# Expert tiles in reverse order, with counted waits for the last six additions

## The diff under test

Tile j now stands for what was tile 70 - j, so the padding comes first and the weights of expert E - 1 - e lie in slot e. The additions of the scan's last chunk stand behind tile 64 instead of 65. The last six tiles (65 to 70) are weighed into six buffers of their own, which lie in a part of `bc` that is no longer read by then. Tile 65 waits as before until all additions ahead of it have landed; each of 66 to 70 waits for a count that VectorE makes on the chip from the expert table and GpSimd reads into a register: all additions ahead of the first of the last six tiles, or, where the expert changes within the six, all ahead of that change.

```diff
+        backwards = w3[:, 7040:7040 + FTP]
+        need = sb("need", [1, FT - UNITS - 2], I32)
+        ye_last = bc[:, 0, 1, :, :].rearrange("p n c -> p (n c)")
...
-        LAST_SCANS = UNITS + 1
+        LAST_SCANS = UNITS
+        FREE = LAST_SCANS + 1
...
+        def weighed(j):
+            return ye[j % YE] if j < FREE else ye_last[:, D * (j - FREE):D * (j - FREE) + D]
...
-                             src[e].rearrange("(k p) h -> p k h", p=P)).then_inc(...)
+                             src[E - 1 - e].rearrange("(k p) h -> p k h", p=P)).then_inc(...)
...
+            po.iota(backwards, [[-1, FTP]], base=FT - 1, channel_multiplier=0, allow_small_or_imprecise_dtypes=True).then_inc(S["pool_const"], 1)
...
-            def add_expert(j):
+            def add_expert(j, others=None):
                 po.wait_ge(S["ye_done"], j + 2)
-                po.wait_ge(S["added"], landed_expert(j) - 16)
+                if others is None:
+                    po.wait_ge(S["added"], landed_expert(j) - 16)
+                else:
+                    po.wait_ge(S["added"], others)
+                    apart(po)
                 po.indirect_dma_start(out[:, :], bass.IndirectOffsetOnAxis(ap=tab.bitcast(U32)[:, j, 0:1], axis=0),
-                                      ye[j % YE], None, compute_op=ALU.add).then_inc(S["added"], 16)
+                                      weighed(j), None, compute_op=ALU.add).then_inc(S["added"], 16)
...
-            for j in range(UNITS - 1, FT):
+            for j in range(UNITS - 1, FREE):
                 if j + XR < FT:
                     gather(j + XR)
                 add_expert(j)
-                if j == LAST_SCANS:
-                    for n in range(TPC):
-                        add_scan(NCH - 1, n, landed_expert(j))
+            for n in range(TPC):
+                add_scan(NCH - 1, n, landed_expert(LAST_SCANS))
+            add_expert(FREE)
+            for j in range(FREE + 1, FT):
+                k = j - FREE - 1
+                add_expert(j, po.value_load(need[0:1, k:k + 1], min_val=landed_expert(FREE) - 16, max_val=landed_expert(FT - 1)))
...
                 ac.wait_ge(S["w2_done"], j + 1)
-                if j >= YE:
+                if j >= FREE:
+                    ac.wait_ge(S["hc_done"], G * (NCH - 1))
+                    ac.wait_ge(S["hd_done"], len(SHARED) * (NCH - 1))
+                elif j >= YE:
                     ac.wait_ge(S["added"], landed_expert(j - YE))
...
-                ve.tensor_tensor(oh_b[g % HOT][:, :, 1, :], iota128[:, 0:FTP].rearrange("p (o j) -> p o j", o=1).to_broadcast(shape),
+                ve.tensor_tensor(oh_b[g % HOT][:, :, 1, :], backwards.rearrange("p (o j) -> p o j", o=1).to_broadcast(shape),
...
                 link(ve.tensor_tensor(ge[:, :, 0:last], jt..., ct...,
-                                      ALU.is_ge))
+                                      ALU.is_lt))          # jt now counts down from FT - 1
                 link(ve.tensor_reduce(etf, ge[:, :, 0:last], AX, ALU.add))
+                tail = slice(FREE + 1, FT)
+                link(ve.tensor_tensor(over_e, etf[:, tail], etf[:, FREE:FT - 1], ALU.not_equal))
+                link(ve.tensor_scalar(need_f, jt[:, tail], -16.0, float(landed_expert(FREE) - 16 + 16 * (FT - 1 - FREE)), ALU.mult, ALU.add))
+                link(ve.tensor_tensor(over_e, over_e, need_f, ALU.mult))
+                link(ve.tensor_tensor_scan(need_f, ones[0:1, 0:FT - FREE - 1], over_e, float(landed_expert(FREE) - 16), ALU.mult, ALU.max))
+                ve.tensor_copy(need[:, :], need_f)
                 ve.tensor_copy(etab[:, :], etf).then_inc(S["etab_ready"], 1)
```

More of the change, by code:

```diff
@@ L190, in program @@
         etf = cut(FTP, 1)
+        over_e = cut(FT - UNITS - 2, 1)
+        need_f = cut(FT - UNITS - 2, 1)
         lo2 = cut(BATCH * NB, NB).rearrange("p (b k) -> p b k", b=BATCH)
@@ L294, in load_up @@
                 sp.dma_start(w[:, e * KC * H:(e + 1) * KC * H].rearrange("p (k h) -> p k h", k=KC),
-                             src[e].rearrange("(k p) h -> p k h", p=P)).then_inc(S["w1_in" if w is w1 else f"w_in{e}"], 16)
+                             src[E - 1 - e].rearrange("(k p) h -> p k h", p=P)).then_inc(S["w1_in" if w is w1 else f"w_in{e}"], 16)
             acc_v = out[0:TOK, :].rearrange("(q j p) d -> q p j d", p=P, j=TPC)
@@ L351, in load_down @@
                 sp.dma_start(w2[:, e * HC * D:(e + 1) * HC * D].rearrange("p (k d) -> p k d", k=HC),
-                             w2_in[e].rearrange("(k p) d -> p k d", p=P)).then_inc(S[f"w_in{e}"], 16)
+                             w2_in[E - 1 - e].rearrange("(k p) d -> p k d", p=P)).then_inc(S[f"w_in{e}"], 16)
             def count_landed(e):
@@ L442, in _ @@
             po.iota(km8, [[1, NB]], base=-NB, channel_multiplier=0, allow_small_or_imprecise_dtypes=True).then_inc(S["pool_const"], 1)
-            po.iota(jt, [[1, FTP]], base=0, channel_multiplier=0, allow_small_or_imprecise_dtypes=True).then_inc(S["pool_const"], 1)
+            po.iota(jt, [[-1, FTP]], base=FT - 1, channel_multiplier=0, allow_small_or_imprecise_dtypes=True).then_inc(S["pool_const"], 1)
             po.iota(c512, [[CH, NCH]], base=0, channel_multiplier=0, allow_small_or_imprecise_dtypes=True).then_inc(S["pool_const"], 1)
@@ L723, in evac_y @@
                     ac.wait_ge(S["dd_put01"], 16 * NCH // 2)
-                ac.activation(ye[j % YE], py[:, 0:D], ACT.Copy, scale=tab[:, j, 1:2]).then_inc(S["ye_done"], 1)
+                ac.activation(weighed(j), py[:, 0:D], ACT.Copy, scale=tab[:, j, 1:2]).then_inc(S["ye_done"], 1)
             ac.sem_inc(S["ye_done"], 1)
@@ L849, in _ @@
             ve.wait_ge(S["ln_back"], 1)
-            ve.wait_ge(S["pool_const"], 10)
+            ve.wait_ge(S["pool_const"], 11)
             link(ve.tensor_copy(lg, pb[:, :].rearrange("p (t c) -> p t c", c=DG)[:, :, 0:2 * NB]))
@@ L1037, in expert_table @@
                 link(ve.tensor_tensor(ge[:, :, 0:last], jt.rearrange("p (j o) -> p j o", o=1).to_broadcast([1, FTP, last]),
-                                      ct[0:1, 0:last].rearrange("p (o k) -> p o k", o=1).to_broadcast([1, FTP, last]), ALU.is_ge))
+                                      ct[0:1, 0:last].rearrange("p (o k) -> p o k", o=1).to_broadcast([1, FTP, last]), ALU.is_lt))
                 link(ve.tensor_reduce(etf, ge[:, :, 0:last], AX, ALU.add))
+                tail = slice(FREE + 1, FT)
[4 more added lines that the diff above has]
+                ve.tensor_copy(need[:, :], need_f)
                 ve.tensor_copy(etab[:, :], etf).then_inc(S["etab_ready"], 1)
```

## What the kernel has to compute

```python
xn = _layernorm(x)                         # x: 2 x 2048 x 256, so 4096 tokens of 256
x = x + scan_branch(xn, ...) + ffn(xn, ...)

def ffn(x, w_gate, w1, w3, w2):            # 8 experts, H = 512, the best 2 for each token
    top_logits, sel = jax.lax.top_k(xt @ w_gate, 2)
    probs = softmax(top_logits)
    h = silu(einsum('td,edh->eth', xt, w1)) * einsum('td,edh->eth', xt, w3)
    y = einsum('eth,ehd->etd', h, w2)
    out = einsum('ktd,tk->td', y[sel.T, t_idx[None, :], :], probs)

def scan_branch(x, ...):                   # tokens sorted by cluster in each batch, then
    h = exp(delta * A) * h + delta * u * B #   a selective scan with 16 states per channel,
    y = sum(h * C) + D * u                 #   and back to the tokens' own order
```

## Where the time went without the edit

| | us |
|---|---|
| median of 3 runs | 773.03 (772.92 to 775.65) |
| the profiled execution | 772.58 |
| its span in the profile | 770.8 |
| PE busy | 640.6 (83%) |
| DVE busy | 653.6 (85%) |
| ACT busy | 508.0 (66%) |
| POOL busy | 564.1 (73%) |

### One profiled run, no edit

How to read it: one execution, slowest core, us unless ns; L and a number is a source line. 1 busy time by engine, 2 the same in 40 slices (tenths; PEclk the granted TensorE clock), 3 DMA queues, 4 the chain that set the end, 5 groups by cost and what they waited for, 6 DMA issues and landing times.

```text
span 770.8 us, 14138 instructions
## 1 busy us (share of the span) xinstructions
PE 640.6 (83%) x4602; PEld 415.4 (54%) x4602; DVE 653.6 (85%) x874; ACT 508.0 (66%) x979; POOL 564.1 (73%) x371
## 2 busy tenths in 40 slices
PE   2742987877999989999998999999989999999980
PEld 1422855444665556566555655655555565556550
DVE  4858867988899999999999999999999999995100
ACT  1322675976777777777777877877777777773320
POOL 3627830258578889988988898897789899988542
PEclk9965998898999999999999999999999999999995
DMA  7992589898735754675475457555656655442331
GB/s 205 363 327 89 162 256 376 313 288 246 176 83 111 172 128 97 144 178 104 111 170 132 97 137 167 106 125 138 134 112 139 151 116 104 87 79 36 49 42 20
DMA packets 66277, 116.99 MB, mean 152 GB/s; under 512 B 12104, under 2 KB 46496, under 8 KB 64160
## 3 DMA queue, kind: packets, MB, share of 16 engines
q1 hardware_dynamic: 44048, 88.78, 39.5%
q0 software_dynamic: 19824, 27.16, 20.6%
q10 hardware_dynamic: 2336, 0.15, 0.2%
HBM read 80.78 MB, written 35.27 MB: 151 GB/s over the span
## 4 chain that ended last, share of the span: by engine, by line
DVE 53%; POOL 13%; DMA 11%; issue 10%; PE 5%; SPq 3%; ACT 2%; DVEq 0%; POOLq 0%; ACTq 0%
DVE ring L1018 28%; DVE pb L1009 16%; POOL xs_d L449 5%; DMA out_dram<-pool,tab 4%; DVE pb L1018 4%; POOL ring L493 3%; DVE ring L1031 2%; DMA ring<-in_L_attn_x_dram 2%; POOL out_dram L480 2%; DMA w2x<-in_L_ffn_w_dram 2%; POOL w2x L456 1%; DMA out_dram<-late,ids 1%; POOL pool L473 1%; SPq L340 1%; DMA xs_d<-w2x,pos_a 1%
## 5 line engine op out<-in xcount | busy, mean ns | idle before, releaser
L493 POOL TENSOR_TENSOR ring<-ring,bc 128x1024 f32<-128x1024 f32 (+1 forms) x127 | 272.5, 2165 | 26.8 <-DVE state L1026 16.0
L1018 DVE TENSOR_TENSOR_SCAN ring<-ring,state,pb 128x512 f32<-128x512 f32 x225 | 277.4, 1269 | 4.5
L640 ACT ACTIVATE ring<-late,aneg 128x512 f32<-128x512 f32 x256 | 164.5, 727 | 6.8 <-DMA late<-dd_d 6.7
L1009 DVE TENSOR_TENSOR pb<-fb,bc 128x1024 f32<-128x1024 f32 x128 | 157.3, 1229 | 4.5 <-ACT fb L651 2.3
L480 POOL DMA_INDIRECT out_dram<-pool,tab x71 | 112.8, 1588 | 48.1 <-DMA out_dram<-late,ids 17.9
L1260 PE MATMUL fb<-w,pool 128*128 x284 | 134.9, 598 | 3.3 <-DVE pool L1058 3.3
L1260 PE MATMUL fa<-w,pool 128*128 x284 | 135.5, 600 | 2.2 <-ACT pool L674 2.2
L1284 PE MATMUL py<-w2x,pool 128*128 x568 | 135.0, 381 | 0.0
L473 POOL DMA_INDIRECT pool<-xn_d,tab x71 | 72.2, 1017 | 63.1 <-DVE ids L970 31.5
L1284 PEld LDWEIGHTS py<-w2x,pool 128*128 128x128 f32 x568 | 103.0, 192 | 11.2
L1260 PEld LDWEIGHTS fb<-w,pool 128*128 128x128 f32 x284 | 54.4, 192 | 57.1 <-issue 55.4
(11 more groups left out here) (220 smaller groups left out, 831.1 us busy)
## 6 DMA issues: line engine op xcount, KB each, us to landing
late<-dd_d SPq DMA_DIRECT2D x256, 128.0 KB
bc<-bc_d SPq DMA_DIRECT2D x64, 256.0 KB, 5.1
w<-in_L_ffn_w_dram SPq DMA_DIRECT2D x16, 512.0 KB, 9.0
ring<-in_L_attn_x_dram SPq DMA_DIRECT2D x8, 512.0 KB, 4.4
out_dram<-ring SPq DMA_DIRECT2D x8, 512.0 KB, 7.2
xn_d<-w2x SPq DMA_DIRECT2D x8, 512.0 KB, 8.0
dd_d<-pool SPq DMA_DIRECT2D x8, 512.0 KB, 5.4
w2x<-in_L_ffn_w_dram SPq DMA_DIRECT2D x8, 512.0 KB, 11.4
```

The source lines that it names most:

```text
L493: return po.tensor_tensor(r, r, bc[:, u // G % 2, 1, states, :].rearrange("p n c -> p (n c)"), ALU.mult)
L640: ins = ac.activation(ring[:, u % RING, n, :], dd[:, u % 2, 0, :], ACT.Exp, scale=aneg[:, NH * g + n:NH * g + n + 1])
L1009: ve.tensor_tensor(pb[:, :].rearrange("p (n c) -> p n c", n=2), pd[:, :].rearrange("p (o c) -> p o c", o=1).to_broadcast([P, 2, CH]), bc[: ...
L1018: ve.tensor_tensor_scan(b if n == NH - 1 and shared(u) else r, r, b, state[:, NH * g + n:NH * g + n + 1], ALU.mult, ALU.add).then_inc(S["s ...
```

## Measured

Faster: a run takes 1.5% less time than it did.

| | before | after |
|---|---|---|
| median | 774.34 us (4 runs, 772.92 to 778.66) | 762.30 us (4 runs, 760.07 to 763.28) |
| the profiled execution | 772.58 us | 760.07 us |
| its span in the profile | 770.8 us | 758.3 us |
| PE busy | 640.6 us (83%) | 639.9 us (84%) |
| DVE busy | 653.6 us (85%) | 654.0 us (86%) |

The ratio of the times is 0.9845, with a 95% interval of 0.9808 to 0.9882: the changed kernel is faster by 9.1 to 14.9 us of 774.34. The engines' busy times are the same within 1 us; what went is waiting. Ratios and their intervals are of runs within 1.5% of the fastest run of their kernel.

The account below looks back on a forecast made before the run. The prediction took the queue of row additions, each waiting for the one before to land, to set the end, not TensorE or VectorE; 773.0 less 10.6 gives 762.4 us, range 759.8 to 766.0.

Parts of the forecast that it names:

- The last additions leave at the cost of an issue: End of the kernel: 66 and 67 leave behind 65 at about 2 us each, with the read of the count.
- The reversed order puts six tiles of one expert at the end: Last tiles: with about a thousand slots per expert, six of one expert end the order; 66 to 70 need no wait.
- The scan's additions move up by 4.5 us, and 65 leaves at 738.9: Behind addition 64, landing at about 728.1: scan's additions go 4.5 us earlier, land at about 738.2; 65 leaves at 738.9.
- The strongest rival: Last additions slow each other in flight, or counts cost as much as landings: about 761.7 again, 775 us; no own chance.
- the products set the pace: After 66 and 67: copy for 69 could start at about 747.2, that for 70 at about 750.5 instead of 751.86.
- The last addition leaves about 0.6 us after its copy begins: Very end: copy for 70 could start at about 750.5, the last addition leaves at about 751.1 instead of 761.71.
- The sum for the end: Last additions: the last one leaves at about 751.1 instead of 761.71, 10.6 us earlier.
- The operations added to the expert table cost nothing: Expert table: five short operations added while the chain stands on the scatter of the sorted rows; nothing counted for them.

## Looking back

### Why the prediction was right, and where it was off

The kernel before ended in a chain of additions to the output: the last ones left one every 4.5 us, because each waited for the landing of the one before (3.8 us) and then 0.7 us for its issue, while ScalarE's copy of the last tile's product had ended 9.4 us before the last addition left (752.33 and 761.71). The prediction named this queue as what sets the end, and that was right. The main cause of the 12.0 us gained (774.34 to 762.30, ratio 0.9845, interval 0.9808 to 0.9882) is that the last five additions no longer wait for each other's landing: with the wait for every earlier landing put back and everything else of the change kept, the kernel took 773.90 us, ratio 1.0009 (0.9976 to 1.0042) to the kernel before, and the time from the addition of tile 65 to that of tile 70 grew from 12.12 to 22.49 us.

Step by step (an addition or a copy is named by its tile):

- The last additions leave at the cost of an issue, about 2 us each. Right: 1.86 us for 66 to 68, of which 1.55 is the instruction and 0.30 issue, with the count read from memory and, in another kernel, with a constant in its place alike.
- The reversed order puts six tiles of one expert at the end. Right with these inputs: each of 66 to 70 left 1.86 to 3.39 us after the one ahead of it, before that one had landed (3.7 us at least).
- The scan's additions move up by 4.5 us, and 65 leaves at 738.9, which is 35.93 us after VectorE's last product for the scan began. Off by 0.93: it left after 36.86, mostly because 64 itself left 0.78 us later than before, counted from that product (22.16 and 21.38 us). It cost nothing, as 69 and 70 waited for their copies.
- The strongest rival was that additions in flight together slow each other. They did not: the six, mostly two at a time in flight, landed 3.7 to 3.9 us after their issue, median 3.8, as the last five of the kernel before (3.5 to 3.9, median 3.8) did one at a time.
- Then the products set the pace, and the copies for 69 and 70 no longer wait for a landing. Right: in the chain of waits only TensorE and ScalarE stand between 712.84 and 748.14, and the last copy begins 47.68 us after VectorE's last product for the scan, where 750.5 less 702.97, or 47.53, was forecast.
- The last addition leaves about 0.6 us after its copy begins. Off: it left 1.30 us after. That is the term of the sum that was mis-sized. In the kernel with a constant in place of the count, and without the semaphore increment behind the wait, it was 0.75 us, so the counted wait and that step are on the path of the last addition for 0.55 us. The prediction had nothing for them there.
- The sum for the end was 10.6 us; measured between the two traces it is 9.76 us. The difference of about 0.85 is the 0.70 just named and 0.15 of the copy.
- The operations added to the expert table cost nothing. Nothing speaks against it: five operations of 0.15 to 0.16 us stand there, and the chain passes through the scatter of the sorted rows at that time, until 105.06 plus 8.82 us.
- The reversed order was given no term of its own. It moves nothing that could be shown: alone it gave a ratio of 0.9967 (0.9926 to 1.0009), and scan unit 8 began at 227.38 us against 227.05 before. By that interval alone an effect of up to 0.7%, some 6 us, stays open.

The gain measured on the medians, 12.0 us, is larger than the 9.76 us of the end. The profiled execution after, the fastest of its four, was 2.99 us ahead already at scan unit 8, and three other kernels with the reversed order were not (227.25 to 228.92 us), so this part is of the execution; the one with the constant took 762.33 us without that lead. Runs of the kernel before on another occasion spread from 768.1 to 778.0 us with a median of 772.67; set against that median the gain is 10.4 us. The lead arose late in the first 200 us: scan unit 0 began 1.28 us later than before (151.10 and 149.82 us), and from 180 to 200 us VectorE was busy for 19.68 us against 16.17 before and 17.33 to 18.30 in the three others. The granted clock of these 20 us was 1.00, against 0.83 before and 0.91 in the others; whether that is the cause was not settled.

The closeness is in part luck. 762.4 us was forecast and 762.30 measured, but 773.0 us, from which the sum started, less the 9.76 us of the end would be 763.2. And how long the kernel before takes at its end differs between executions: with the order of the tiles alone reversed, the last addition left 54.78 us after VectorE's last product for the scan began and not 58.74, so the 9.76 us hold for the two traces compared.

The waits could go only between tiles that share no token. The page "DMA: Bandwidth & Descriptors" of the Trainium skill, section "Rules for kernel authors", says why: an accumulating DMA reads its destination and writes it later, and another write to the same bytes in between is lost, so one has to wait for the earlier one's semaphore. No run here lets two additions meet on a row. What the trace shows is that additions to different rows, two at a time in flight, cost each other nothing: six of them landed in 3.7 to 3.9 us each.

### What to carry to other kernels

When a tail consists of DMAs that wait for one another, look at what the wait protects: where a fact about the data says that two cannot collide (here two tiles of one expert hold no common token), order the work so that such tiles come last, give each a buffer of its own, and let the queue issue them back to back. What can be gained is the distance to the next limit, here the last copy, and not the whole sum of the landings. A wait whose count is made on the chip cost about half a microsecond on the last step, and nothing between the first four of the six additions, which left 1.86 us apart with it and without it.

### What the hardware showed beyond that

VectorE's last product for the scan, two operands from SBUF and 128x1024 numbers, took 1.22 us in the kernels before and after, but 4.49 us in the kernel in which the last additions wait for every landing again, where GpSimd multiplied during it:

```profile
704.29 1.57 POOL L502 DMA_INDIRECT out_dram<-late,ids  x1 [0.30 <-issue]
...
704.83 4.49 DVE L1103 TENSOR_TENSOR ring<-ring,bc 128x1024 f32<-128x1024 f32 x1
...
705.31 2.92 POOL L508 TENSOR_TENSOR ring<-ring,bc 128x1024 f32<-128x1024 f32 x1
```

It ended at 709.32, 1.09 us after GpSimd's product (708.23), as though it had waited for that and then run nearly its whole length. GpSimd's product took its usual time (2.92 us, and 2.93 to 2.94 in the four other kernels), so VectorE bore the whole loss. With the order alone reversed VectorE's product met only the end of GpSimd's: it took 1.45 us and again ended 1.09 us after it (704.74 and 703.65). In the kernel before and in the changed one GpSimd's product began 0.9 us after VectorE's had ended. The page "SBUF — State Buffer" of the Trainium skill, section "SBUF: two separate sides", has VectorE and GpSimd share a pair of ports which one holds for a whole instruction while the other is blocked; the 4.49 us agree with that. The section gives the pair to whichever starts first. By the records VectorE's product began 0.48 us ahead of GpSimd's, but 0.54 us behind the row addition in the first row above, with which GpSimd was already at work. The other way round, a row addition that GpSimd began while VectorE's product ran took 1.91 to 2.12 us instead of about 1.6, and in all five traces it ended 1.45 or 1.46 us after that product. So by these rows the engine that was at work first made the other wait.

Where the two fell differed between the profiled executions, and it moved the scan's last additions, which wait for what is worked out from that product: with the waits for every landing put back the first of them left 7.63 us after the addition of tile 64 (723.80 to 731.43), in the changed kernel 4.60 us after it (722.13 to 726.73). Counted from the beginning of that product, though, it left at about the same place in both (26.60 and 26.76 us), as tile 64 had left earlier in the first (18.97 and 22.16 us).
